# Attention in a mixture-of-experts block on one core: the scores computed once, with the queries on the partitions, and the weights transposed for the values

## The chip, the cores and the metric

One core of a Trainium2 chip runs the whole kernel. The metric is the device time of one launch in microseconds, lower is better; the median of the timed runs counts.

## The reference, cut to what matters

The input is 16 sequences of 256 tokens with 256 features, and a condition for each sequence. All is fp32.

```python
shift = silu(t) @ W_ada.T + b_ada
h = ln(x) + shift                                   # 16 x 256 x 256
qkv = (h @ Wqkv.T).reshape(b, n, 3, H, HD)          # H = 16 heads of HD = 64
q, k, v = ln(q-part), ln(k-part), v-part            # layer norm over the 64 of a head
scores = einsum('bhnd,bhmd->bhnm', q, k) / sqrt(64)
attn = softmax(scores)                              # over the 256 keys
o = einsum('bhnm,bhmd->bhnd', attn, v)
x = x + o @ Wout.T
# then: a gate over 8 experts, the best 512 of 4096 tokens for each,
# two layers of an expert with gelu between them, added back into the tokens
```

## The kernel before

**Stages.** The first stage loads and splits the weights. The attention stage goes over the 16 batches (a batch is one sequence). The last stage picks the tokens of each expert and runs the experts; the change doesn't touch it. A weight or activation that needs more than the short fp32r format is kept as a high and a low part (w_hi, w_lo, qk_hi, qk_lo, o_hi, o_lo), and a product takes three passes (`three_passes`, L487 to L489).

**Units and steps.** Two heads form a unit; a batch has eight units, and the code goes through eight steps hp = 0 to 7 for each batch. `over_batches` writes out batches -1, 0, 1, 14, 15 and 16 and loops over the rest. Each engine has its own copy of that loop with the work in an order written out by hand, and waits on semaphores that count units (u = 8 b + hp). An engine's queue is in order: what waits holds up all that is behind it.

**Work of a step, on each engine.** PE: four transpositions turn the normalised q and k (qn) of the next unit into the bank pq (L1370); a chunk (L487 to L489 into ch, 128 tokens by 512 features, six products of 512 columns) of the next batch's q, k or v, in steps 0, 1, 3, 4, 5 and 7 two of them, as CHUNKS lists; the values av of the unit before (L1392), its row sums by a product with ones (L1396), then the scores of this unit: first the row maxima are put in as negative numbers with neg_ident (L1408), then twelve products (L1417) with keys on the partitions and queries along the columns; at last a rough version of the next unit's scores with queries on the partitions, from the high parts alone, into mx (L1430), of which only the row maximum is used. Step 0 has in addition the output projection of the batch before (`wout`, 48 products), step 1 the transposition of the next input (xT), step 6 the transposition of tok and the gate.
ACT: evacuates pq into qkT (L1032, L1034), rounds it to qk_hi (L1038), evacuates chunks (raw and sq, or V), takes the exponential of the scores (L1065, 128x1024 at once), and makes the reciprocal of the row sums as exp(-ln) (L1059, L1061); rounds the result to o_hi (L1070).
DVE: the maxima of mx (L1241), the division of av by the row sums with one correction step (L1222, L1223, L1226), the sums of squares of a chunk (`head_sums`, L1187), and, twice a batch, `normalise` (four products of 512 columns, L866), and the row statistics and normalised rows of the input and of the tokens (`row_stats`, `token_rows`, `input_rows`).
POOL: the sum of the two key halves of prob (L952), qk_lo (L959), o_lo (L964), and `refine`, the last steps of the inverse square root, begun on ACT by `power_guess`.

**Banks.** Two PSUM banks ch take the chunks and the other single products in turn, in the order of `batch_slots`; the bank of a slot is free when the reader of the slot two before it has read it (`take_bank`, `bank_free`). pq and av are one bank each, mx and sc two each; mx and sc have no second copy. prob, m, qkT, qk_hi and qk_lo have two copies.

## Time and profile before

| | |
|---|---|
| median of 3 runs (lowest to highest) | 1192.31 us (1189.59 to 1192.9) |
| the profiled execution: its own time, its span | 1186.95 us, 1185.2 us |
| PE busy | 1088.4 us, 92% of the span |
| DVE, ACT, POOL busy | 793.0, 774.3, 556.1 us |
| mean granted clock of PE | 0.962 of full |

How to read it: the busy times are shares of one execution; the attention stage reaches from about 30 to about 900 us of the span, the choice of tokens to about 1000, the experts to the end. In a timeline a row gives the start, the length, the engine, the line of the code, the operation, the tile written and the tiles read, the shape and the number of instructions merged in it; brackets hold the idle time of the engine before it and what ended that time. Matmuls overlap: the length of one is more than the distance to the next.

### The profile page before, as it was taken

How to read it: one execution, taken by the hardware profiler on the slowest of the kernel's cores; microseconds unless marked ns; L12 is line 12 of the kernel's file. 1: busy time of each engine (PE TensorE's matmuls, PEld its weight loads, DVE VectorE, ACT ScalarE, POOL GpSimd, SP SyncE). 2: the span in 40 equal slices, each digit the busy share in tenths (PEclk: the TensorE clock that was granted, in tenths of full speed). 3: DMA queues.
4: the chain of work that ended last, by engine and by line, in shares of the span. 5: the costliest groups of instructions: out<-in, count | busy, mean ns of one | idle time of the engine just before them, and what ended most of it. 6: DMA issues, size and time to landing. Idle time of an engine off the chain costs nothing.

```text
span 1185.2 us, 24660 instructions
## 1 busy us (share of the span) xinstructions
PE 1088.4 (92%) x8355; PEld 841.6 (71%) x8355; DVE 793.0 (67%) x1616; ACT 774.3 (65%) x1458; POOL 556.1 (47%) x597
## 2 busy tenths in 40 slices
PE   6899999999999999999999999999994128999996
PEld 6667777777777777777777777777753026989995
DVE  5686767667675767676666757676655885777773
ACT  5787777868687878778687878787772004445541
POOL 2454545556464545455464645454561003454332
PEclk9999999999999999999999999999997567999998
DMA  5000000010100000000101000000004212554322
GB/s 177 19 10 19 19 19 19 18 35 0 35 18 18 18 18 18 18 18 18 35 0 35 18 18 18 18 9 19 11 19 161 49 57 71 150 153 126 107 26 28
DMA packets 31773, 48.60 MB, mean 41 GB/s; under 512 B 7920, under 2 KB 28528, under 8 KB 30448
## 3 DMA queue, kind: packets, MB, share of 16 engines
q1 hardware_dynamic: 25584, 39.49, 10.1%
q0 software_dynamic: 6144, 8.52, 3.9%
q8 instruction: 27, 0.44, 0.2%
q14 instruction: 18, 0.15, 0.0%
HBM read 35.29 MB, written 12.71 MB: 41 GB/s over the span
## 4 chain that ended last, share of the span: by engine, by line
PE 86%; DVE 7%; issue 2%; POOL 2%; ACT 2%; DMA 1%; SPq 0%; DVEq 0%; POOLq 0%; ACTq 0%
PE ch L487 14%; PE ch L489 12%; PE ch L488 12%; PE av L1392 10%; PE sc L1417 9%; PE sc L1408 6%; PE pq L1370 5%; PE av L1396 5%; PE mx L1430 2%; DVE hit L739 2%; PE sc L487 1%; PE sc L489 1%; PE sc L488 1%; PE ch L1444 1%; PE ch L1350 1%
## 5 line engine op out<-in xcount | busy, mean ns | idle before, releaser
L959 POOL TENSOR_TENSOR qk_lo<-qkT,qk_hi 128x512 fp32r<-128x512 f32 x128 | 169.5, 1324 | 259.4 <-ACT qk_hi L1038 236.6
L952 POOL TENSOR_TENSOR prob_sum<-prob 128x512 f32<-128x512 f32 x128 | 165.2, 1291 | 81.2 <-ACT prob L1065 81.0
L1222 DVE TENSOR_TENSOR av<-av,rec 128x256 f32<-128x256 f32 x128 | 55.1, 431 | 205.4 <-ACT rec L1061 200.5
L487 PE MATMUL ch<-w_hi,hT_lo 128*128 128x512 f32 x384 | 170.5, 444 | 1.1 <-DVE hT_lo L1215 1.1
L1241 DVE TENSOR_REDUCE m<-mx 128x4 bf16<-128x1024 f32 x128 | 155.4, 1214 | 0.0
L1065 ACT ACTIVATE prob<-sc 128x1024 f32<-128x1024 f32 x128 | 130.9, 1023 | 37.4 <-PE sc L1417 35.6
L489 PE MATMUL ch<-w_hi,hT_hi 128*128 128x512 f32 x384 | 151.7, 395 | 0.0
L488 PE MATMUL ch<-w_lo,hT_hi 128*128 128x512 f32 x384 | 151.5, 395 | 0.0
L1392 PE MATMUL av<-prob,V 128*64 128x256 f32 x1024 | 139.6, 394 | 6.3 <-DVE oT L1226 4.3
L866 DVE TENSOR_TENSOR qn<-raw,rstd 128x512 f32<-128x512 f32 x128 | 119.3, 990 | 32.7 <-POOL rstd L928 32.7
L964 POOL TENSOR_TENSOR o_lo<-oT,o_hi 128x256 fp32r<-128x256 f32 x128 | 101.1, 790 | 26.2 <-ACT o_hi L1070 26.2
L1392 PEld LDWEIGHTS av<-prob,V 128*64 128x64 f32 x1024 | 62.6, 136 | 64.5 <-issue 43.1
L1032 ACT ACTIVATE qkT<-pq,vec 128x256 f32<-128x256 f32 x128 | 71.8, 561 | 54.3 <-PE pq L1370 54.3
L582 POOL DMA_INDIRECT out<-yout,index x32 | 52.3, 1633 | 106.2 <-DVE yout L859 99.8
L627 ACT ACTIVATE yT<-ch,b_sb 128x512 f32<-128x512 f32 x64 | 44.1, 689 | 86.1 <-PE ch L489 78.9
L1187 DVE TENSOR_REDUCE ssum<-sq 128x8 f32<-128x512 f32 x128 | 87.1, 681 | 15.2 <-ACT sq L1017 13.5
L487 PEld LDWEIGHTS ch<-w_hi,hT_lo 128*128 128x128 f32 x384 | 72.2, 188 | 22.9 <-DVE hT_lo L1215 1.2
L1038 ACT ACTIVATE qk_hi<-qkT 128x512 fp32r<-128x512 f32 x128 | 80.7, 630 | 11.6
L1015 ACT ACTIVATE raw<-ch 128x512 f32<-128x512 f32 x128 | 75.1, 587 | 16.2 <-PE ch L489 14.4
L1417 PE MATMUL sc<-qk_hi,qk_lo 64*128 64x256 f32 x512 | 85.6, 330 | 0.0
L489 PEld LDWEIGHTS ch<-w_hi,hT_hi 128*128 128x128 f32 x384 | 72.4, 188 | 18.1
L1396 PE MATMUL av<-prob_sum,ones 128*64 128x256 f32 x512 | 77.8, 382 | 1.9 <-POOL prob_sum L952 1.9
(201 smaller groups left out, 2779.5 us busy)
## 6 DMA issues: line engine op xcount, KB each, us to landing
fcw<-experts SPq DMA_DIRECT2D x8, 2048.0 KB
x_sb<-x SPq DMA_DIRECT2D x16, 256.0 KB, 2.7
xr_sb<-x SPq DMA_DIRECT2D x16, 256.0 KB, 2.7
out<-tok SPq DMA_DIRECT2D x16, 256.0 KB, 2.2
rows_dram<-xh SPq DMA_DIRECT2D x16, 256.0 KB, 2.2
prob<-w_qk SPq DMA_DIRECT2D x2, 512.0 KB, 6.8
qn<-w_qk SPq DMA_DIRECT2D x2, 512.0 KB, 7.4
V<-w_vT SPq DMA_DIRECT2D x2, 512.0 KB, 7.3
```

Source lines behind the costliest of these rows:

```text
L487: nc.tensor.matmul(psum, l_lo, r_hi, start=first, stop=False)
L488: nc.tensor.matmul(psum, l_hi, r_lo, start=False, stop=False)
L489: return nc.tensor.matmul(psum, l_hi, r_hi, start=False, stop=last)
L866: return nc.vector.tensor_tensor(qn[par][:, c, :].rearrange("p (h d) -> p h d", d=HD), raw[:, c, :].rearrange("p (h d) -> p h d", d=HD), r ...
L952: nc.gpsimd.tensor_tensor(prob_sum[(hp - 1) % 2][:, :, :], pr[:, :, 0, :], pr[:, :, 1, :], ALU.add).then_inc(prob_summed, 1)
L959: nc.gpsimd.tensor_tensor(qk_lo[par][:, :], qkT[par][:, :], qk_hi[par][:, :].bitcast(F32), ALU.subtract).then_inc(lo_ready, 1)
L964: nc.gpsimd.tensor_tensor(o_lo[:, pair, :], oT[pair % 2][:, :], o_hi[:, pair, :].bitcast(F32), ALU.subtract).then_inc(o_split, 1)
L1065: nc.scalar.activation(prob[hp % 2][:, :], sc[:, :], ACT.Exp, scale=HD ** -0.5).then_inc(prob_ready, 1)
L1241: nc.vector.tensor_reduce(m[(hp + 1) % 2][:, :], mx[:, :].rearrange("p (a j) -> p a j", a=4), AX.X, ALU.max).then_inc(max_ready, 1)
L1392: nc.tensor.matmul(av[hh * HD:(hh + 1) * HD, 0:N], V[gpar][:, jt, i * P + hh * HD:i * P + (hh + 1) * HD], prob[(hp - 1) % 2][:, at:at + N] ...
L1396: ins = nc.tensor.matmul(av[hh * HD:(hh + 1) * HD, N:2 * N], ones[:, :], prob_sum[(hp - 1) % 2][:, hh, :], start=True, stop=True)
L1417: ins = nc.tensor.matmul(sc[:, at:at + N], k_part[par][rows, keys], q_part[par][rows, 0:N], start=False, stop=(k_part is qk_hi and q_part ...
```

## The change

The scores are computed once, by twelve products with the queries on the partitions and the keys along the columns, straight after the values; the rough scores, the maxima put in by neg_ident and the product with ones are gone. The scale -1/8 is folded into q (`q_vec`), so sc holds the negative scaled scores and their minimum is the exact negative maximum. DVE takes it from sc into m; ACT takes four exponentials of 256 columns with m as bias and scale -1, each of which also writes its row sum (row_sum); DVE takes the reciprocal (inverse); POOL multiplies prob by it in place (normalised). Then PE transposes the eight 128x128 blocks of prob into mx, DVE copies mx to SBUF (probT), and PE multiplies by the values. This makes a unit's values come two steps after its scores and no longer one. The k half of qkT moves from ACT to DVE, o_lo from POOL to DVE, o_hi is made from av directly. The output projection moves from slot (0, 2) to slot (1, 3); its reader on DVE, the store of tok behind it, the row statistics, `normalise` and the variance each move by a step or within their step. In steps 2 and 6 the scores stand ahead of the values.

```diff
-        out += [(0, 2, "wout", "dve"), (6, 0, "tokT", "act"), (6, 1, "gate", "dve")]
+        out += [(1, 3, "wout", "dve"), (6, 0, "tokT", "act"), (6, 1, "gate", "dve")]
...
-                        need(prob_ready, u)
-                        need(attended, u - 2)
-                        pr = prob[(hp - 1) % 2][:, :].rearrange("p (h t n) -> p h t n", h=2, t=TT)
-                        nc.gpsimd.tensor_tensor(prob_sum[(hp - 1) % 2][:, :, :], pr[:, :, 0, :], pr[:, :, 1, :], ALU.add).then_inc(prob_summed, 1)
-                    if isinstance(b, int) and b == 0 and hp == 1:
-                        refine(b, 0)
+                        need(inverse_ready, u)
+                        pr = prob[(hp - 1) % 2][:, :].rearrange("p (g n) -> p g n", n=N)
+                        r = inverse[(hp - 1) % 2][:, :].rearrange("p (g o) -> p g o", o=1).to_broadcast([P, 2 * TT, N])
+                        nc.gpsimd.tensor_tensor(pr, pr, r, ALU.mult).then_inc(normalised, 1)
...
-                    if (cur and hp > 1) or (hp == 0 and prv):
-
-                        for pair in ((hp - 2,) if hp else (UNITS - 2, UNITS - 1)):
-                            need(o_hi_ready, u - 1 if pair != UNITS - 1 else u)
-                            nc.gpsimd.tensor_tensor(o_lo[:, pair, :], oT[pair % 2][:, :], o_hi[:, pair, :].bitcast(F32), ALU.subtract).then_inc(o_split, 1)
-                    if hp == 0 and cur and not (isinstance(b, int) and b == 0):
+                    if hp == 1 and cur:
...
+                                             bias=q_vec[:, 1:2], scale=q_vec[:, 0:1]).then_inc(q_evacuated, 1)
...
+                        power_guess(b, 0)
...
-                        need(attended, u)
...
+                    if (cur and hp > 1) or (hp < 2 and prv):
+                        need(attended, u - 1)
+                        if hp == 2 and prv:
+                            need(slot_filled, through("slot", b, (1, 3)))
+                        nc.scalar.activation(o_hi[:, (hp - 2) % UNITS, :], av[:, 0:N], ACT.Copy).then_inc(o_hi_ready, 1)
+                    if ahead:
+
+                        need(qk_evacuated, u + 2)
+                        need(scored, u)
+                        nc.scalar.activation(qk_hi[par][:, :], qkT[par][:, :], ACT.Copy).then_inc(hi_ready, 1)
                     if cur:
-                        need(scored, u + 1)
-                        need(attended, u - 1)
-                        nc.scalar.activation(prob[hp % 2][:, :], sc[:, :], ACT.Exp, scale=HD ** -0.5).then_inc(prob_ready, 1)
-                    if (cur and hp > 0) or (hp == 0 and prv):
-                        need(divided, u)
-                        if hp == 1 and prv:
-                            need(slot_filled, through("slot", b, (0, 2)))
-                        nc.scalar.activation(o_hi[:, (hp - 1) % UNITS, :], oT[(hp - 1) % 2][:, :], ACT.Copy).then_inc(o_hi_ready, 1)
+                        need(max_ready, u + 1)
+                        need(prob_transposed, u - 1)
+                        need(inverse_ready, u - 1)
+                        for g in range(2 * TT):
+                            ins = nc.scalar.activation(prob[hp % 2][:, g * N:(g + 1) * N], sc[:, g * N:(g + 1) * N], ACT.Exp,
+                                                       bias=m[hp % 2][:, g:g + 1], scale=-1.0, accum_out=row_sum[hp % 2][:, g:g + 1])
+                        ins.then_inc(prob_ready, 1)
                     if live:
...
+                nc.vector.tensor_scalar(q_vec[:, :], vec[:, GQ:GQ + 2], -HD ** -0.5, None, ALU.mult).then_inc(q_vec_ready, 1)
...
+                    if (cur and hp > 1) or (hp < 2 and prv):
+
+                        need(prob_transposed, u - 1)
+                        need(attended, u - 2)
+                        nc.vector.tensor_copy(probT[:, :], mx[:, :]).then_inc(probT_ready, 1)
                     if (cur and hp > 0) or (hp == 0 and prv):
-                        need(o_split, u - 2)
-                        need(inverse_ready, u)
...
-                        nc.vector.scalar_tensor_tensor(o[:, :], av[:, N:2 * N], 2.0, o_raw[:, :], ALU.subtract, ALU.mult).then_inc(divided, 1)
-                    if hp == 3 and has_second(b):
-                        need(x_in, (b + 3) * 16)
-                        row_stats(x_sb, 0)
+
+                        need(prob_ready, u)
+                        need(normalised, u - 2)
+                        nc.vector.reciprocal(inverse[(hp - 1) % 2][:, :], row_sum[(hp - 1) % 2][:, :]).then_inc(inverse_ready, 1)
+                    if hp == 6 and nxt:
+                        normalise(b, 4)
+                    if hp in (1, 4, 5) and (cur if hp < 2 else nxt):
+                        head_sums(b, hp - 1, 1)
+                    if hp == 0 and cur:
+                        head_sums(b - 1, 7, 1)
+                    if (hp == 1 and cur) or (hp == 5 and (nxt or prv) and not last_entry):
+
+                        need(rstd_ready, through("newton", b, hp - 1) - 1)
+                        if hp == 5:
+                            nc.vector.tensor_scalar(var[:, NH:NH + 4], mv[:, :, 1], 0.5, 0.5 * EPS, ALU.mult, ALU.add)
+                        if cur if hp == 1 else nxt:
+                            need(chunk_summed, through("chunk", b, (hp - 1, 1)))
+                        ins = nc.vector.tensor_scalar(var[:, 0:NH], ssum[:, :], 0.5 / HD, 0.5 * EPS, ALU.mult, ALU.add)
+                        ins.then_inc(var_ready, 1)
+                    if (cur and nxt) or (cur and hp < UNITS - 1) or (nxt and hp == UNITS - 1):
+
+                        need(q_evacuated, u + 2)
+                        nc.vector.tensor_scalar(qkT[(hp + 1) % 2][:, N:2 * N], pq[:, N:2 * N], vec[:, GK:GK + 1], vec[:, BK:BK + 1],
+                                                ALU.mult, ALU.add).then_inc(qk_evacuated, 1)
+                    if cur:
+
+                        need(scored, u + 1)
+                        need(prob_ready, u - 1)
+                        nc.vector.tensor_reduce(m[hp % 2][:, :], sc[:, :].rearrange("p (g n) -> p g n", n=N), AX.X, ALU.min).then_inc(max_ready, 1)
                     if hp in (0, 3, 4, 7) and (cur if hp < 2 else nxt):
                         head_sums(b, hp, 0)
+                    if (cur and hp > 1) or (hp < 2 and prv):
+
+                        need(o_hi_ready, u - 1)
+                        pair = (hp - 2) % UNITS
+                        nc.vector.tensor_tensor(o_lo[:, pair, :], av[:, 0:N], o_hi[:, pair, :].bitcast(F32), ALU.subtract).then_inc(o_split, 1)
+                    if hp == 2 and prv:
+                        need(slot_filled, through("slot", b, (1, 3)))
+                        need(xr_in, b * 16)
+                        need(tok_out, (b - 1) * 16)
+                        need(xh2_ready, b - 1)
+                        nc.vector.tensor_tensor(tok[:, :, :].rearrange("p t d -> p (t d)"), xr_sb[:, :, :].rearrange("p t d -> p (t d)"),
+                                                ch[slot_bank(b, (1, 3))][:, :], ALU.add).then_inc(dve_read, 1)
...
-                        need(pre_scored, u + 2)
-                        need(scored, u)
-                        nc.vector.tensor_reduce(m[(hp + 1) % 2][:, :], mx[:, :].rearrange("p (a j) -> p a j", a=4),
-                                                AX.X, ALU.max).then_inc(max_ready, 1)
-                    if hp in (0, 3, 4, 7) and (cur if hp < 2 else nxt):
-                        head_sums(b, hp, 1)
                     if isinstance(b, int) and b < 0 and hp == 5:
                         low_parts(1, 0)
                         low_parts(1, 1)
-                    if hp == 5 and nxt:
-                        normalise(b, 4)
...
+                    if hp == 2 and has_second(b):
+                        need(x_in, (b + 3) * 16)
+                        row_stats(x_sb, 0)
+                    if hp == 3 and prv:
+
+                        need(dve_read, through("dve", b, (1, 3)))
+                        if last_entry:
+                            last_stats()
+                        else:
+                            row_stats(tok, 2)
+                    if hp == 1 and cur:
                         normalise(b, 0)
...
+            def scores(u, par):
+
+                need(lo_ready, u + 1)
+                need(prob_ready, u)
+                for it in range(TT):
+                    for q_part, k_part in ((qk_lo, qk_hi), (qk_hi, qk_lo), (qk_hi, qk_hi)):
+                        for hh in range(2):
+                            rows = slice(hh * HD, (hh + 1) * HD)
+                            at = (hh * TT + it) * N
+                            ins = nc.tensor.matmul(sc[:, at:at + N], q_part[par][rows, it * P:(it + 1) * P], k_part[par][rows, N:2 * N],
+                                                   start=(q_part is qk_lo), stop=(q_part is qk_hi and k_part is qk_hi))
+                ins.then_inc(scored, 1)
...
+                    behind = (cur and hp > 1) or (hp < 2 and prv)
+                    if behind:
+
+                        need(normalised, u - 1)
+                        need(probT_ready, u - 2)
+                        pr = prob[hp % 2]
+                        for hh in range(2):
+                            for jt in range(TT):
+                                for it in range(TT):
+                                    at = (hh * TT + it) * N + jt * P
+                                    to = (hh * TT + jt) * N + it * P
+                                    ins = nc.tensor.transpose(mx[:, to:to + P], pr[:, at:at + P], ident)
+                        ins.then_inc(prob_transposed, 1)
                     if live:
                         chunk(b, hp, 0)
                     if hp == 6 and prv:
                         bank = take_bank(b, (6, 0))
-                        need(dve_read, through("dve", b, (0, 2)))
+                        need(dve_read, through("dve", b, (1, 3)))
                         transposed(bank, tok)
-                    if (cur and hp > 0) or (hp == 0 and prv):
-
-                        need(prob_ready, u)
-                        need(divided, u - 1)
-                        i = (hp - 1) % GU
-                        gpar = ((hp - 1) // GU) % 2
+                    if cur and hp in (2, 6):
+                        scores(u, hp % 2)
+                    if behind:
+
+                        need(probT_ready, u - 1)
+                        need(o_split, u - 2)
+                        i = (hp - 2) % GU
+                        gpar = ((hp - 2) // GU) % 2
                         if i == 0:
 
-                            need(act_read, through("act", b, (1, 1)) if hp == 5 else through("act", b, (0, 0)) - 1)
-                            if isinstance(b, int) and b == 0:
-                                need(ones_ready, 2)
+                            need(act_read, through("act", b, (1, 1)) if hp == 6 else through("act", b, (0, 0)) - 1)
                         for jt in range(TT):
                             for hh in range(2):
-                                at = hh * TT * N + jt * N
-                                nc.tensor.matmul(av[hh * HD:(hh + 1) * HD, 0:N], V[gpar][:, jt, i * P + hh * HD:i * P + (hh + 1) * HD],
-                                                 prob[(hp - 1) % 2][:, at:at + N], start=(jt == 0), stop=(jt == TT - 1))
-                        need(prob_summed, u)
-                        for hh in range(2):
-                            ins = nc.tensor.matmul(av[hh * HD:(hh + 1) * HD, N:2 * N], ones[:, :], prob_sum[(hp - 1) % 2][:, hh, :],
-                                                   start=True, stop=True)
+                                at = (hh * TT + jt) * N
+                                ins = nc.tensor.matmul(av[hh * HD:(hh + 1) * HD, 0:N], V[gpar][:, jt, i * P + hh * HD:i * P + (hh + 1) * HD],
+                                                       probT[:, at:at + N], start=(jt == 0), stop=(jt == TT - 1))
                         ins.then_inc(attended, 1)
-                    if cur:
-
-                        need(prob_ready, u)
-                        need(max_ready, u + 1)
-                        need(lo_ready, u + 1)
...
-                    if ahead:
-
-                        need(hi_ready, u + 2)
-                        need(max_ready, u + 1)
...
+                    if cur and hp not in (2, 6):
+                        scores(u, hp % 2)
...
+                    if hp == 1 and prv:
+                        bank = take_bank(b, (1, 3))
+                        need(o_split, u - 2)
```

## Rows read from the trace of the kernel before

**Rows 1.** Windows and PE timeline: one batch, one step of it (start, length).
```profile
453.39:507.77 54.38, 54.38 (x426) 40.55 (x425) 36.31 (x71) 41.91 (x84) 28.86 (x33) 1.00 0.06 19
...
453.39 0.60 PE L1350 MATMUL ch<-con,tok 128*128 128x128 f32 x4
...
500.78 0.60 PE L1370 MATMUL pq<-con,qn 128*128 128x128 f32 x4
...
502.70 1.08 PE L1392 MATMUL av<-prob,V 128*64 128x256 f32 x8
503.62 0.60 PE L1396 MATMUL av<-prob_sum,ones 128*64 128x256 f32 x4
504.15 0.61 PE L1408 MATMUL sc<-neg_ident,m 128*128 128x256 bf16 x4
504.69 0.39 PE L1417 MATMUL sc<-qk_hi,qk_lo 64*128 64x256 f32 x2
...
505.50 0.40 PE L1430 MATMUL mx<-qk_hi 64*128 64x256 f32 x4
505.83 0.51 PE L487 MATMUL ch<-w_hi,hT_lo 128*128 128x512 f32 x1
...
507.34 0.60 PE L1370 MATMUL pq<-con,qn 128*128 128x128 f32 x4
507.77 0.60 PE L1350 MATMUL ch<-con,tok 128*128 128x128 f32 x4
```

**Rows 2.** Timeline of ACT and PE in the last batch and behind it.
```profile
872.24 1.02 ACT L1065 ACTIVATE prob<-sc 128x1024 f32<-128x1024 f32 x1 [0.61 <-PE sc L1417]
...
876.82 1.03 ACT L1065 ACTIVATE prob<-sc 128x1024 f32<-128x1024 f32 x1 [0.62 <-PE sc L1417]
...
890.03 0.39 PE L1417 MATMUL sc<-qk_hi,qk_lo 64*128 64x256 f32 x2
...
897.70 0.39 PE L487 MATMUL ch<-wo_hi,o_lo 128*128 128x256 f32 x1 [0.71 <-POOL o_lo L964]
```

**Rows 3.** Timeline of ACT in the same steps as rows 1.
```profile
505.71 1.03 ACT L1065 ACTIVATE prob<-sc 128x1024 f32<-128x1024 f32 x1 [0.37 <-PE sc L1417]
...
508.03 0.56 ACT L1032 ACTIVATE qkT<-pq,vec 128x256 f32<-128x256 f32 x1
508.48 0.57 ACT L1034 ACTIVATE qkT<-pq,vec 128x256 f32<-128x256 f32 x1
```

**Rows 4.** Timeline of DVE in the same batch.
```profile
459.83 0.73 DVE L1148 TENSOR_SCALAR xh<-tok,mv,rstd 128x256 f32<-128x256 f32 x2
...
490.09 0.74 DVE L1134 BATCH_NORM_STATS2 bn<-tok 128x6 f32<-128x256 f32 x2
...
505.44 0.43 DVE L1222 TENSOR_TENSOR av<-av,rec 128x256 f32<-128x256 f32 x1 [2.44 <-ACT rec L1061]
...
506.64 1.21 DVE L1241 TENSOR_REDUCE m<-mx 128x4 bf16<-128x1024 f32 x1
...
507.77 4.12 DVE L866 TENSOR_TENSOR qn<-raw,rstd 128x512 f32<-128x512 f32 x4
```

**Rows 5.** Timeline of DVE behind the attention.
```profile
906.56 0.35 DVE L721 RECIPROCAL top<-top 128x32 f32<-128x32 f32 x1
...
915.02 0.09 DVE L739 DVE_READ_ACCUMULATOR hit<-gates_upper,trial 128x1 bf16 x1
```

**Rows 6.** Timeline of POOL in the same steps.
```profile
505.00 0.75 POOL L964 TENSOR_TENSOR o_lo<-oT,o_hi 128x256 fp32r<-128x256 f32 x1
...
507.16 1.27 POOL L952 TENSOR_TENSOR prob_sum<-prob 128x512 f32<-128x512 f32 x1
```

**Rows 7.** Source view of line 866 (ns: shortest, median, longest).
```profile
L866 DVE TENSOR_TENSOR qn<-raw,rstd x128: 676/679/1785, 25.5 to 858.9; 128x512 f32<-128x512 f32 x128
```

**Rows 8.** PE timeline and a window (PE, PEld, DVE, ACT, POOL, clock), batch 0.
```profile
48.30 1.98 PE L1392 MATMUL av<-prob,V 128*64 128x256 f32 x8 [3.26 <-DVE oT L1226]
...
49.00:50.00 1.00, 1.00 (x6) 0.55 (x5) 0.91 (x3) 1.00 (x4) 0.00 (x0) 0.50 0.00 0
```

122 lines of the change are left out of this document (25 added, 97 removed).

## The prediction

> **What bounds it now.** I read the windows first. One batch of eight steps takes 54.38 us, from one transposition of tok (L1350) to the next [rows 1]. In it PE is busy all the time at the full clock, DVE 36.3 us, ACT 41.9, POOL 28.9 [rows 1]. The PE timeline of a step shows each matmul group starting where the one before it lets it: the kernel is PE-bound as long as chunks of the next batch fill the gaps. In batch 15, which has no chunks, two exponentials lie 4.58 us apart [rows 2]: there the step is set by the chain scores, exponential, values. So: what does PE do less of, and which chain or engine takes over?
>
> **PE work.** Per unit the change removes, by start to start [rows 1]: the sums by ones 0.53 us (503.62 to 504.15), the maxima put in by neg_ident 0.54 (to 504.69), the pre-scores mx 0.33 (505.50 to 505.83): 1.40. The twelve score matmuls stay (0.81), so do the value matmuls (0.92). It adds eight transpositions of prob, 128x128, fp32. Four of this kind start at 507.34 and the next four at 507.77: 0.108 us each, so 0.87 for eight. Net 0.53 us per unit, 4.2 per batch: PE work becomes 50.1 us. Bounds of the eight: 0.87, since nothing in the rows issues them faster, and 2.2 (eight times 0.27, if none overlapped: four last 0.60 [rows 1] at starts 0.108 apart, so one lasts 0.60-3x0.108 = 0.27).
>
> The Trainium skill (TensorE: Matmul & The Clock Gate, Part 4: PE-mode transpose) gives about 275 ns for one in a kernel. Taken as a cost each, this would make the eight 2.2 us, PE work 0.8 us per unit more than before instead of 0.53 less, and PE alone 100 us slower over 16 batches. The rows show the next one 0.108 us later, and the measurement decides.
>
> **New work elsewhere, per unit.** DVE loses the three divisions (0.43 each [rows 4]), about 1.2 us. It gains the copy of probT from PSUM, 1024 wide (the 1024-wide reduction takes 1.21 [rows 4]; I take 1.22), the reciprocal (0.35 for 32 columns [rows 5], four columns 0.2), the k half of qkT (0.43 for a 256-wide operation [rows 4], two columns of scalars more: 0.5) and o_lo (0.43). The reduction moves from mx to sc. Sum +2.3-1.2 = +1.1, about 9 us per batch with 36.3 there: 45. DVE is then nearly as full as PE.
> POOL loses prob_sum (1.27) and o_lo (0.75) and gains one product of 1024 columns: two rows 256 columns apart differ by 0.52 us, so 1.27+2x0.52 = 2.3, I take 2.37 [rows 6]. Bounds 2.1 (four times 0.52, nothing fixed) and 3.0 (four times 0.75).
> ACT: the 1.03 us exponential becomes four of 256 columns with a bias column and a sum. Activations of 256 columns with two scalar columns start 0.45 us apart (508.03, 508.48 [rows 3]); DVE's read of an accumulator lasts 0.085 [rows 5]. I take four times 0.48, with the last one's end 2.0 us. Bounds 1.6 (1.03 plus three times the 0.19 by which 0.45 exceeds a quarter of 1.03) and 2.6 (four times 0.57 and 0.085, nothing overlapping).
> The exponential's price is also given by the Trainium skill (ScalarE: Activation LUTs, What ACT_TABLE_LOAD costs): 186 ns plus 0.833 ns a column, 93 for a pointer operand, neighbours overlapping by 93, about 1.7 us for four without their sums. The estimate by that page would shorten the batch below by 0.3 us, 5 us in all.
> Latencies: 1.02 us from the first score matmul to a reader (504.69 to 505.71 [rows 1, 3]), 0.69 from the first of four transpositions (507.34 to 508.03), so 1.12 from the first of eight, 0.05 to 0.1 between other engines.
>
> **The new chain.** A unit's path is now: scores, DVE minimum 1.22, exponentials 2.0, reciprocal 0.2, POOL product 2.37, eight transpositions 1.12, DVE copy 1.22, values. It spans two steps. From scores to scores it is 1.02+1.27+2.05+0.24+2.44+1.12+1.30+0.92 = 10.4 us, 5.2 per step, below the 5.5 us or so of a step with two chunks. But steps 2 and 6 have none, and the queues are in order: DVE's reciprocal of unit k-1 stands behind the copy of unit k-2. I walk one batch from the start of step 2 (time 0), each queue in order, each operation at the later of its engine and its inputs.
> Step 2: q/k transpositions to 0.4, prob of unit 0 to 1.3, scores(2) to 2.2; the copy is 1.55 to 2.77, so the values wait 0.65. The reciprocal of unit 1 comes only at 2.7, its product runs 2.95 to 5.3, and PE, done at 4.2, waits 1.15 for unit 1's transpositions. Steps 3 to 5 have chunks that cover the copy; the row statistics, moved to steps 2 and 3 ahead of a copy (two readings 0.74 [rows 4], with what follows them 1.05), cost PE only 0.1 twice. Step 5 ends at 23.7.
> Step 6: the minimum of unit 5 is ready at 23.55, its exponentials at 25.6: scores(6) wait 0.2. DVE reaches the normalisation at 26.55, right behind the reciprocal that frees the product. These qn products read two SBUF tiles. Alone one takes 0.68, beside POOL up to 1.79 [rows 7]; at 507.77 four take 4.12, beginning while POOL's prob_sum runs (507.16 to 508.43) [rows 4, 6]: one waits for the other. With 2.37 of POOL in their middle, four take 2.4+2.4 = 4.8, to 31.35. Now behind them wait, on DVE, the k half of unit 7 (to 31.85), the minimum of unit 6 (33.0), o_lo and logit (33.5), xh and xh2 (two take 0.73 [rows 4], four 1.35; they meet qk_lo on POOL and end at 35.3) and the copy of unit 5 (36.5). PE had finished step 6 at 28.4; its next transpositions need qn and the k half: 31.95, a wait of 3.55. Its values wait for the copy to 36.6, another 1.8. Before, the normalisation stood last in step 5 and PE had 4 us of other work over it.
> Steps 7 and 0 run at PE's pace to 46.05. Step 1: scores(1) at 49.8, minimum to 52.05, exponentials 52.1 to 54.1. wout now takes the chunk bank of (1,1), two slots before it; ACT reads that bank only after the exponentials, at 54.6. PE had finished chunk and xT at 52.65, so wout waits 2.0. Before, wout took the bank of (0,0), long read. wout's 48 matmuls end at 60.3, DVE's second normalisation lies under them, and step 2 begins with everything ready, as assumed at 0.
> Check: waits 0.65+1.15+0.2+0.2+3.55+1.8+2.0 = 9.55, with 50.1 of work 59.7; switches between groups make up the 0.6. A batch of 60.3 is 5.9 more than 54.38.
>
> **The sum.** Fifteen such batches: +88.5. The last one runs by the chain at 5.2 instead of 4.58 for six steps: +3.7, and its last unit needs 11.5 us from scores to o_lo where it needs 7.7 now (890.03 to 897.70 [rows 2]): +3.8. Loads of weights and the part behind the attention stay. The profiled execution's own time is 1186.95 (span 1185.2): 1186.95+88.5+7.5 = 1283. The median of the runs shown is 1192.31, 0.5% above it; the forecast is not moved for that. The edits that cost nothing: q_vec and the missing memset, once, under the weight loads; the removed Ln and reciprocal exponential, since ACT waits for scores anyway; the later store of tok, SP's queue having a whole batch for it. If that cover were gone, each of them is under 0.5 us per batch.
>
> **Rivals.**
> (1) The other side: the distance of two units hides the waits and PE stays the bound: 50.1 per batch, -63, +7.5: 1131. For it: in steps 3, 4, 5, 7 and 0 the walk has PE waiting hardly at all. Against it: the step 6 block on DVE, 9.9 us from 26.55 to 36.5, over which PE has only about 4.5 us of work that needs none of it. It decides on whether waits sum to less than 3.7 us a batch, where no change is reached; the step 6 block alone is priced at 5.35.
> (2) The waits are there, but POOL's product doesn't run inside the normalisation (it starts before or after), so 2.4 and 0.6 of meeting qk_lo vanish: 57.3 per batch, 1238.
> (3) The waits make PE's clock fall too. At 48.30 the first value matmuls come after 3.26 us of idleness, eight take 1.98 instead of 1.08, and the granted clock of that stretch is 0.50, the 1.2 GHz level [rows 8]. After the 3.55 in step 6 transpositions and a chunk would take 5.4 instead of 2.8, of which the 1.8 us wait hides half: +0.9 to 1.3 per batch, 1297 to 1303.
> (4) Exponentials of 2.6 or products of 3.0: each +1.2 to 1.6 per batch, 1301 to 1307.
>
> **How the numbers follow.** Forecast as walked 0.46 (1260 to 1295), (3) or (4) 0.24, (2) 0.14, (1) 0.10 with its part-way forms, 0.06 for waits that just cancel the gain. A run within 0.3% is no difference here: the three runs before spread by that. Hence faster 0.11, same 0.04, slower 0.85. The range reaches from below (2) to (3) and (4) together: 1205 to 1330. The likeliest case is 1283.
>
> **What would show it.** Transpositions of mx by prob 0.108 us apart and 50 us of PE work a batch; otherwise the first part is wrong. Steps 2 to 3: PE's transpositions of prob released by POOL's product, over 1 us. Step 6 to 7: the q/k transpositions released by DVE over 3 us; the qn groups near 4.8 us; then values released by the copy. Step 1: the first wout matmul released by ACT's V, 2 us. DVE near 45 of 60 us. Wrong would be: a batch under 54.4, PE busy over 95% of a batch, or exponentials outside 1.6 to 2.6 us for four.

## The result, and the profile after

The changed kernel takes 1308.22 us (median of 4, 1306.09 to 1310.1), the kernel before 1190.95 us in the runs beside it: 1.0984 times as long, 95% interval 1.0956 to 1.1012. The profiled execution took 1306.09 us (span 1304.3), 119.1 us more than that of before. The forecast was 1283, in a range of 1205 to 1330.

PE is no longer busy all the time. The windows of two batches in a row, each from one transposition of tok to the next (PE, PEld, DVE, ACT, POOL busy, then clock); they answer to the first row of [rows 1]:

```profile
442.65:503.48 60.83, 52.74 (x394) 40.96 (x393) 45.37 (x77) 38.07 (x118) 27.34 (x25) 1.00 0.06 17
503.48:565.55 62.07, 55.32 (x394) 43.01 (x393) 45.36 (x77) 38.18 (x117) 27.32 (x25) 0.95 0.06 17
```

Two kinds of batches alternate: 60.83 us at the full clock, 62.07 us with a stretch at half. Thirteen of them, from 135.06 to 933.52, take 61.42 us on average; before it was 54.38 [rows 1]. DVE has 45.4 us of work, as forecast.

Step 6 and the start of step 7, in the first of the two (timeline of PE):

```profile
442.65 0.60 PE L1364 MATMUL ch<-con,tok 128*128 128x128 f32 x4
443.83 0.39 PE L1356 MATMUL sc<-qk_hi,qk_lo 64*128 64x256 f32 x2 [0.58 <-ACT prob L1058]
...
445.75 1.06 PE L1446 MATMUL ch<-wg_sb,tokT 128*128 128x8 f32 x8
449.37 0.66 PE L1383 MATMUL pq<-con,qn 128*128 128x128 f32 x4 [2.57 <-DVE qkT L1228]
449.87 1.04 PE L1396 MATMUL mx<-con,prob 128*128 128x128 f32 x8
450.66 0.48 PE L483 MATMUL ch<-w_hi,hT_lo 128*128 128x512 f32 x1
...
453.65 1.08 PE L1418 MATMUL av<-probT,V 128*64 128x256 f32 x8 [1.35 <-DVE probT L1204]
454.67 0.39 PE L1356 MATMUL sc<-qk_hi,qk_lo 64*128 64x256 f32 x2
...
455.58 0.50 PE L483 MATMUL ch<-w_hi,hT_lo 128*128 128x512 f32 x1
```

and in the second:

```profile
502.61 1.04 PE L1396 MATMUL mx<-con,prob 128*128 128x128 f32 x8
503.48 0.60 PE L1364 MATMUL ch<-con,tok 128*128 128x128 f32 x4
...
510.20 1.12 PE L1383 MATMUL pq<-con,qn 128*128 128x128 f32 x4 [2.56 <-DVE qkT L1228]
511.11 1.92 PE L1396 MATMUL mx<-con,prob 128*128 128x128 f32 x8
512.68 0.78 PE L483 MATMUL ch<-w_hi,hT_lo 128*128 128x512 f32 x1
...
515.52 1.27 PE L1418 MATMUL av<-probT,V 128*64 128x256 f32 x8
```

What to see: PE waits 2.6 us for DVE. In the first batch it then runs at speed and waits 1.35 us more for the copy; its values start at +11.00, which means 11.00 us after the start of the batch, here and below. In the second the same wait is followed by work at half speed (eight transpositions 1.92 instead of 1.04 us, window 511.48:512.48 at clock 0.50), so there is no second wait, but the values come at +12.04. The cause on DVE and POOL (their timelines):

```profile
504.82 0.17 DVE L1209 RECIPROCAL inverse<-row_sum 128x4 f32<-128x4 f32 x1
505.62 4.07 DVE L862 TENSOR_TENSOR qn<-raw,rstd 128x512 f32<-128x512 f32 x4 [0.63 <-POOL rstd L924]
509.62 0.53 DVE L1228 TENSOR_SCALAR qkT<-pq,vec 128x256 f32<-128x256 f32 x1
...
528.97 1.31 DVE L1223 TENSOR_SCALAR var<-ssum 128x32 f32<-128x32 f32 x1
...
534.90 2.50 DVE L862 TENSOR_TENSOR qn<-raw,rstd 128x512 f32<-128x512 f32 x4 [2.70 <-POOL rstd L924]
```
```profile
505.45 1.89 POOL L947 TENSOR_TENSOR prob<-prob,inverse 128x1024 f32<-128x1024 f32 x1
```

Four qn take 4.07 us with the product inside them and 2.50 without; the difference, 1.57, is most of the product's 1.89. The `var` of 32 columns takes 1.31 here, where it meets a product; the shortest of its kind takes 0.17. The other waits of PE in a batch:

```profile
534.57 0.38 PE L483 MATMUL ch<-wo_hi,o_lo 128*128 128x256 f32 x1 [2.30 <-ACT V L1008]
...
543.22 1.08 PE L1418 MATMUL av<-probT,V 128*64 128x256 f32 x8 [0.41 <-DVE probT L1204]
...
545.28 1.09 PE L1396 MATMUL mx<-con,prob 128*128 128x128 f32 x8 [0.39 <-POOL prob L947]
...
548.14 0.65 PE L1418 MATMUL av<-probT,V 128*64 128x256 f32 x4 [0.37 <-DVE probT L1204]
```

PE's own work fell less than forecast. The seven waits of the batch of 60.83 us add up to 7.97 us; what is left, 52.9 us, is 1.5 less than the 54.38 of before, not 4.2. In the lines above the values take 1.02 us to the start of the scores (453.65 to 454.67) and the scores 0.91 to the start of the chunk (454.67 to 455.58); before it was 0.92 and 0.81 [rows 1].

The 119.1 us, cut at the transpositions of tok (first 135.06 us after, 127.11 before; last 1019.96 and 902.06):

| stretch | before | after | more |
|---|---|---|---|
| start to the first transposition of tok | 127.1 | 135.1 | 8.0 |
| 13 batches | 707.0 | 798.5 | 91.5 |
| the next, into batch 15 | 48.0 | 56.7 | 8.7 |
| last units, wout | 20.1 | 29.7 | 9.7 |
| the rest | 283.1 | 284.3 | 1.2 |

### The profile page after: what moved, and what is told of

The parts are those of the page before. It is cut to its first block, busy times and chain, and to the rows that moved or that the text cites. A ratio compares the mean times of both kernels' runs of the same rounds, so it can differ in the third digit from the quotient of the medians.

```text
span 1304.3 us, 23806 instructions
## 1 busy us (share of the span) xinstructions
PE 1092.4 (84%) x7843; PEld 873.6 (67%) x7843; DVE 937.3 (72%) x1744; ACT 714.8 (55%) x1970; POOL 532.6 (41%) x468
## 4 chain that ended last, share of the span: by engine, by line
PE 60%; DVE 19%; issue 11%; ACT 6%; POOL 1%; DMA 1%; DVEq 0%; ACTq 0%; SPq 0%; POOLq 0%
PE ch L483 10%; PE av L1418 9%; PE ch L485 8%; PE ch L484 8%; PE sc L1356 6%; PE mx L1396 6%; DVE probT L1204 5%; ACT prob L1058 3%; PE pq L1383 3%; DVE qn L862 2%; DVE bn L1123 1%; DVE hit L735 1%; DVE m L1234 1%; PE sc L483 1%; PE sc L485 1%
## 5 line engine op out<-in xcount | busy, mean ns | idle before, releaser
L947 POOL TENSOR_TENSOR prob<-prob,inverse 128x1024 f32<-128x1024 f32 x128 | 242.7, 1896 | 383.9 <-DVE inverse L1209 383.7
L1058 ACT ACTIVATE prob<-sc,m 128x256 f32<-128x256 f32 x512 | 235.5, 476 | 88.8 <-DVE m L1234 88.7
L1204 DVE COPY probT<-mx 128x1024 f32<-128x1024 f32 x128 | 156.5, 1223 | 102.1 <-PE mx L1396 100.9
L1234 DVE TENSOR_REDUCE m<-sc 128x4 f32<-128x1024 f32 x128 | 156.0, 1218 | 97.4 <-PE sc L1356 97.3
L1418 PE MATMUL av<-probT,V 128*64 128x256 f32 x1024 | 145.1, 406 | 35.5 <-DVE probT L1204 33.5
L1396 PE MATMUL mx<-con,prob 128*128 128x128 f32 x1024 | 144.3, 287 | 6.2 <-POOL prob L947 6.1
L1396 PEld LDWEIGHTS mx<-con,prob 128*128 128x128 f32 x1024 | 124.5, 149 | 11.0 <-POOL prob L947 10.8
L1022 ACT ACTIVATE qkT<-pq,q_vec 128x256 f32<-128x256 f32 x128 | 75.3, 588 | 83.6 <-PE pq L1383 83.6
L1383 PE MATMUL pq<-con,qn 128*128 128x128 f32 x512 | 83.2, 288 | 40.4 <-DVE qkT L1228 39.4
L1058 ACT ACTIVATION_READ_ACCUMULATOR prob<-sc,m 128x1 f32 x512 | 106.6, 208 | 0.0
```

The costliest lines, as they stand in the source:

```text
L947: nc.gpsimd.tensor_tensor(pr, pr, r, ALU.mult).then_inc(normalised, 1)
L1058: ins = nc.scalar.activation(prob[hp % 2][:, g * N:(g + 1) * N], sc[:, g * N:(g + 1) * N], ACT.Exp, bias=m[hp % 2][:, g:g + 1], scale=-1.0 ...
L1204: nc.vector.tensor_copy(probT[:, :], mx[:, :]).then_inc(probT_ready, 1)
L1234: nc.vector.tensor_reduce(m[hp % 2][:, :], sc[:, :].rearrange("p (g n) -> p g n", n=N), AX.X, ALU.min).then_inc(max_ready, 1)
L1383: ins = nc.tensor.transpose(pq[:, at * P:(at + 1) * P], qn[gpar][:, c, i * P:(i + 1) * P], ident)
L1396: ins = nc.tensor.transpose(mx[:, to:to + P], pr[:, at:at + P], ident)
```

## The experiments

All are edits of the changed kernel, timed against the kernel before. A period is the distance from one transposition of tok to the next.

**Four single causes.** Where is the wait of wout, does the block in step 6 cost by its order, and what does the product cost, on POOL, on ACT, and not at all?

First run, wout and xT change places:

```diff
-        out += [(1, 3, "wout", "dve"), ...
+        out += [(1, 2, "wout", "dve"), ...
-        out += [(1, 2, "xT", "act")]
+        out += [(1, 3, "xT", "act")]
```

> wout and xT change places in step 1: wout takes the chunk bank of (1,0), long read, and xT the one of (1,1). Theory (the 2.3 us wait of wout is a wait for that bank, and it lies on PE's path): the wait goes, while hT and its two parts now come behind wout and hold the copy of step 2 by about 0.6 us. About 1.7 us less per batch, 14 batches: 1308 to 1284 (1278 to 1292). Rival (the batch is set by a chain over DVE and POOL, and PE waits somewhere anyway): what is saved at wout comes back in steps 2 and 3, at most 5 us gained, 1303 or more.

Measured 1283.43 us, ratio 1.0766 (1.0736 to 1.0796). The wait is gone, wout starts 2.9 us earlier in its batch, and 1 us of that goes to the copy of step 2, which PE now awaits 1.38 us instead of 0.41. The wait lay on PE's path, as the theory had it. The gain came although the clock got worse: step 7 runs at half clock for a while in every one of the 13 batches now, and in 7 of them in the changed kernel.

Second run, normalise behind k half and minimum:

```diff
-                    if hp == 6 and nxt:
-                        normalise(b, 4)
...
                         nc.vector.tensor_reduce(m[hp % 2][:, :], sc[:, :]...).then_inc(max_ready, 1)
+                    if hp == 6 and nxt:
+                        normalise(b, 4)
```

> On DVE, in step 6, the normalisation of qn moves behind the k half of unit 7 and the minimum of unit 6. Theory (the step 6 block costs by what it holds up): the exponentials of unit 6 start at about 507.3 instead of 511.3, the product of POOL is nearly over when qn begins; the q/k transpositions start 0.4 us earlier or, if the four qn meet qk_lo on POOL, up to 1 us later, the copy and the values 0.5 to 1 us earlier, and fewer batches lose the clock: 0.5 to 1.5 us per batch, 1285 to 1300. Rival (only the length of the DVE queue between gate and the transpositions counts, in whatever order): within 5 us of 1308.

Measured 1323.85 us, ratio 1.1127 (1.1097 to 1.1156): worse by 16, which neither had. PE timeline:

```profile
512.57 0.60 PE L1364 MATMUL ch<-con,tok 128*128 128x128 f32 x4
...
520.00 1.11 PE L1383 MATMUL pq<-con,qn 128*128 128x128 f32 x4 [3.26 <-DVE qn L862]
...
524.97 1.08 PE L1418 MATMUL av<-probT,V 128*64 128x256 f32 x8
```

The exponentials of unit 6 did come 3.8 us earlier within the batch (+4.02 against +7.83), and nobody was waiting for them. The transpositions wait for the last of qn and k half, and now the minimum stands before it too: +7.43 instead of +6.72, mostly at half clock.

Third run, the whole product on ACT:

```diff
-                        nc.gpsimd.tensor_tensor(pr, pr, r, ALU.mult).then_inc(normalised, 1)
...
                         nc.scalar.activation(qk_hi[par][:, :], qkT[par][:, :], ACT.Copy).then_inc(hi_ready, 1)
+                    if (cur and hp > 0) or (hp == 0 and prv):
+                        need(inverse_ready, u)
+                        pr = prob[(hp - 1) % 2]
+                        for g in range(2 * TT):
+                            ins = nc.scalar.activation(pr[:, g * N:(g + 1) * N], pr[:, g * N:(g + 1) * N], ACT.Copy,
+                                                       scale=inverse[(hp - 1) % 2][:, g:g + 1])
+                        ins.then_inc(normalised, 1)
```

> The product of prob by the inverse sums moves from POOL to ACT, as four activations of 256 columns with a column as scale (about 1.8 us), ahead of the exponentials of the next unit, where ACT waits 1.26 us for the minimum. Theory (DVE and POOL hold each other up): the four qn of step 6 take about 2.5 us instead of 4.07, the small var operations 0.1 to 0.2 instead of 1.3 to 1.4, PE waits about 1.0 instead of 2.56 in step 6 and hardly loses its clock; ACT's exponentials come 0.5 to 0.8 us later. Net about 2 us less per batch: 1278 (1265 to 1290). Rival (ACT's queue is the tight one once it carries 14 us more per batch): 1308 or more.

Measured 1364.09 us, ratio 1.1448 (1.1418 to 1.1478): the rival. Locally the theory holds (DVE, then PE):

```profile
468.01 2.47 DVE L862 TENSOR_TENSOR qn<-raw,rstd 128x512 f32<-128x512 f32 x4
```
```profile
470.99 0.66 PE L1384 MATMUL pq<-con,qn 128*128 128x128 f32 x4 [0.44 <-DVE qkT L1229]
473.25 1.97 PE L1397 MATMUL mx<-con,prob 128*128 128x128 f32 x8 [1.60 <-ACT prob L1051]
```

qn 2.47, the wait 0.44. But the product stands on ACT behind qk_hi, which waits for DVE's k half, and ahead of the exponentials: PE waits 1.60 for it in step 7, its clock falls there, and the chain comes back later: the transpositions of step 3 wait 2.10 and wout 3.10. Period 64.85.

Fourth run, the product cut to 4 columns (rows left unnormalised):

> The product of prob by the inverse sums is cut to 4 columns: the rows stay unnormalised. It takes 0.25 us or less on POOL instead of 1.89. Theory (the product costs where it lies inside the normalisation, and in step 3): qn 2.5 instead of 4.07, var not held, the 0.39 wait in step 3 gone, fewer clock falls: about 3 us less per batch, 1262 (1250 to 1275). Rival (DVE's own work in step 6 sets the wait, whatever POOL does): at most 0.5 us per batch, 1300 or more.

Measured 1250.91 us, ratio 1.0505 (1.0475 to 1.0536), at the lower end of the theory's range, period 57.95, with the clock at 1.00 in step 7 of every batch but the last. Its DVE:

```profile
480.22 2.46 DVE L862 TENSOR_TENSOR qn<-raw,rstd 128x512 f32<-128x512 f32 x4
```

So the product costs 57 us where it stands, though POOL is busy 41% of the span; and without it the kernel is still 60 us slower than before. The wait of 0.39 in step 3 is gone, but the one for the copy behind it grew from 0.37 to 0.97; wout still waits 1.74.

**The clock, the block in step 6, a split.** Fifth run, rstd first:

```diff
+                    if hp == 5 and (nxt or prv) and not (isinstance(b, int) and b == B):
+                        refine(b, 4)
                     if (cur and nxt) or ...:
...
                         nc.gpsimd.tensor_tensor(qk_lo[par][:, :], ...).then_inc(lo_ready, 1)
-                    if hp == 5 and (nxt or prv) and not (isinstance(b, int) and b == B):
-                        refine(b, 4)
```

> On POOL, in step 5, the four operations that make rstd go ahead of qk_lo instead of behind it. Theory (PE's wait in step 6 is a wait for the end of DVE's qn and k half, us for us): rstd is ready at about 503 instead of 505.5, qn begins 0.67 us earlier, the product of POOL 0.45 earlier, so the q/k transpositions come 0.5 to 0.7 us earlier in each batch, and where the shorter idle stretch keeps the clock up, 1 us more: 10 to 18 us less than 1308, 1290 to 1298. Rival (the meeting with POOL sets the end of qn, whenever it begins; or scores(6) now wait for qk_lo, 1.3 us later): no gain, 1305 or more.

Measured 1308.8 us, ratio 1.0985 (1.0951 to 1.1019): no gain, as the rival had it. Sixth run, the gap filled, behind the gate:

```diff
+                    if hp == 6 and cur:
+                        for k in range(22):
+                            nc.tensor.transpose(mx[:, 0:P], con[:, 0:P], ident)
```

> 22 transpositions of the identity into mx (free then, results unused) are put behind the gate matmuls of step 6, so that PE works through most of its 2.56 us wait. Theory (in 6 of 13 batches the idle stretch also drops the clock to half for 6 us, which costs 1.24 us a batch): the clock is 1.00 in every batch, the period 60.8 instead of 61.4, about 8 us less in all: 1300 (1297 to 1303). Rival (the 0.6 us by which the mean batch exceeds 60.8 has another cause): 1306 to 1310, with clock falls gone or not.

Measured 1303.47 us, ratio 1.0932 (1.0904 to 1.096), between the two. The gain of 5 us is hardly clear of the noise: this interval and that of the changed kernel (1.0956 to 1.1012) touch. The profiled execution is the slowest of its six, 1307.1 us, and its 13 batches take 61.41 us on average, as in the changed kernel. The clock of step 7 is 1.00 in all its batches with chunks, and still periods of 60.8 and 62.2 alternate. The reason for that stands elsewhere; PE timeline and a window of it:

```profile
225.94 0.58 PE L483 MATMUL ch<-wo_hi,o_lo 128*128 128x256 f32 x1 [2.29 <-ACT V L1008]
226.32 0.41 PE L484 MATMUL ch<-wo_lo,o_hi 128*128 128x256 f32 x1
```
```profile
226.00:227.00 1.00, 1.00 (x5) 1.00 (x6) 0.73 (x2) 0.80 (x2) 0.14 (x1) 0.50 0.00 0
```

Now wout, behind its own 2.3 us wait, runs its first 3 us at half clock in every second batch, and takes 7.35 us instead of 5.86. That also explains the fifth run: its transpositions do come 0.62 us earlier (+6.10), and in the batch set against the 60.83 one wout again takes 7.35. Over 13 batches its clock is at half for 75 us, and for 48 in the changed kernel. Two waits of about 2 us or more in a batch offer the clock two places to fall; closing or shortening the one in step 6 brought falls at the other, where the changed kernel had none.

Seventh run, the rows later (`hp == 6` becomes `hp == 7` for `token_rows` and `input_rows`):

> The rows xh and xh2 that DVE computes in step 6 (1.02 and 0.73 us) move to the end of step 7, behind the copy of unit 5. Theory (the values of step 7 wait 1.35 us for the copy, which stands behind these rows, in batches at the full clock; in batches at half clock the copy is in time): about 1.1 us less in 7 or 8 of 15 batches: 1300 (1296 to 1304). Rival (what holds DVE in step 6 is qn and the minimum alone; the rows hold steps 7 and 0 just as much where they are now): within 3 us of 1308.

Measured 1325.96 us, ratio 1.1122 (1.1084 to 1.1159): worse by 18. The values stay at +11.0 to +12.0, since step 7 is at half clock in every batch but the first, a new wait of 0.36 us for the copy appears in step 0, and wout takes 7.3 us.

Eighth run, half of the product on ACT, half on POOL:

> POOL multiplies the first two of the four 256-column pieces of prob (about 0.95 us instead of 1.89), ACT the other two (0.85 us) behind qk_hi, where it waits 1.26 us for the minimum. Theory (the cost of the product goes by its length on POOL, and ACT has room for 0.85 us but had none for 1.7): half of what leaving the product out gave, 1280 (1272 to 1290), qn of step 6 near 3.2 us. Rival (any product on ACT, in order ahead of the exponentials, puts the chain back more than it saves): 1308 or more.

Measured 1310.92 us, ratio 1.0996 (1.096 to 1.1031): no gain again. The four qn take 3.31 us, the values of step 7 come at +9.52 instead of +11.00, and the clock is full there in every batch with chunks. But in step 3 PE waits for ACT's half, which stands behind qk_hi (ACT, then PE), and wout is at half clock:

```profile
546.17 0.89 ACT L1058 ACTIVATE prob<-prob,inverse 128x256 f32<-128x256 f32 x2
```
```profile
547.16 1.06 PE L1406 MATMUL mx<-con,prob 128*128 128x128 f32 x8 [1.34 <-issue]
```
```profile
534.01 0.58 PE L484 MATMUL ch<-wo_hi,o_lo 128*128 128x256 f32 x1 [2.23 <-ACT V L1009]
534.39 0.42 PE L485 MATMUL ch<-wo_lo,o_hi 128*128 128x256 f32 x1
```

The 1.34 us are put down to no releaser, but they end 0.1 us behind ACT's half (547.06). This is the third run's fault at half its size.

**Both waits at once.** After eight runs the theory was: each repair is taken back as long as the other long wait stands. The fifth, sixth and eighth runs fit it; the first doesn't, since it kept 25 us with the wait of step 6 in place. Ninth, PE's part of the edit, wout behind the scores of step 2:

```diff
-                    if hp == 1 and prv:
-                        bank = take_bank(b, (1, 3))
...
                     if cur and hp in (2, 6):
                         scores(u, hp % 2)
+                    if hp == 2 and prv:
+                        bank = take_bank(b, (1, 3))
...
```

> wout moves on PE from the end of step 1 to step 2, behind the q/k and prob transpositions and scores(2); on ACT o_hi(0) goes behind the exponentials of unit 2. Theory (three waits of steps 2 and 3, 0.41, 0.39 and 0.37 us, and the 2.3 us for the bank are all work of other engines that could lie under wout's 5.9 us): the only wait left there is about 1 us of scores(2) for the exponentials of unit 1; the first chunk of step 3 starts 3.0 us earlier, and wout no longer loses the clock: 1308 to 1266 (1258 to 1275). Rival (these waits are slack of a chain over POOL and DVE that runs on below wout): the waits come back in steps 3 to 5, 1285 or more.

Measured 1289.14 us, ratio 1.0812 (1.0791 to 1.0832), in the rival's range, though 19 us less than the changed kernel. wout starts without a wait and takes 5.95, and the first chunk of step 3 starts 1.67 us earlier in its batch, in a batch that had lost 1 us at step 7. But in step 3 the values then wait 1.83 us for the copy: a wait came back where the rival had it. The clock of step 7 is at half in two batches of three, and in the third it falls behind this new wait (PE timeline):

```profile
598.39 1.78 PE L1433 MATMUL av<-probT,V 128*64 128x256 f32 x8 [1.84 <-DVE probT L1207]
```

Tenth, step 7 alone, PE's part of the edit:

```diff
+                    if live and hp == 7:
+                        chunk(b, hp, 0)
                     if ahead:
...
                         ins.then_inc(prob_transposed, 1)
                     if live:
-                        chunk(b, hp, 0)
+                        chunk(b, hp, 1 if hp == 7 else 0)
```

> Step 7 alone: PE makes chunk (7,0) ahead of the q/k transpositions and chunk (7,1) ahead of the values; DVE copies the gate's logits ahead of the minimum and the rows xh and xh2 go to the end of step 7; rstd ahead of qk_lo as in the fifth run. Theory (PE's idleness of 2.6 and 1.4 us is filled by 2.8 us of chunk work that depends on neither, and the copy no longer stands behind the rows): scores(7) end 3.5 us earlier in a batch, of which wout's clock fall may take back 1.5: 1273 (1258 to 1285). Rival (what the rows delay in steps 7 and 0 now costs, as in the seventh run, +17): 1300 or more.

Measured 1284.96 us, ratio 1.0785 (1.0766 to 1.0804). The scores of step 7 come at +9.98 instead of +12.02, and step 0 begins at +10.88 instead of +14.43, the 3.5 us expected; then step 0 waits 1.60 for the copy, and wout at half clock (periods 59.1 and 60.6) takes the rest.

Eleventh, both:

> The ninth and tenth together, and rstd ahead of qk_lo in step 1 as well. Theory (no wait over 1.3 us is left in a batch, so the clock never falls, and PE is again the bound at 50 to 51 us of work and 4 us of waits): period 54.5 to 56 us, 1308 - 14 x 5.9 = 1225 (1210 to 1235), the last batch unchanged. Rival (DVE, with 45 us of work in a strict order, becomes the bound near 57): 1250 or more.

Measured 1241.08 us, ratio 1.041 (1.0394 to 1.0427). Alone the two gave 19 and 23 us, together 67. Two things lie in the 25 us of difference. The eleventh has a third edit that neither had, rstd ahead of qk_lo in step 1: DVE's qn waits 0.18 us for rstd there and 2.72 in the ninth, and the wait for the copy in step 3 is 0.97 instead of 1.83. That is 0.86 us a batch, about 11 us in 13 batches as an estimate; this edit wasn't run alone. The rest goes with the clock, which is never at half in the 13 batches, and was for 58 us of them in the ninth run and 27 in the tenth. So part of each gain, though not all of the 25 us, is kept only where the other has taken the long wait away. A batch of it:

```profile
415.06:472.02 56.96, 52.64 (x395) 40.85 (x394) 46.23 (x77) 38.38 (x118) 27.77 (x25) 1.00 0.06 18
```

Clock 1.00 through the batch, waits of 1.58, 0.97, 0.60, 0.58 and 0.44 us left. It is 6 us above the upper end of what was expected: the 1.58 us in step 0 were not counted, though the tenth run had shown them (1.60).

Twelfth, these five waits too:

> The eleventh run, and four more changes of order: the product is split as in the eighth run, but ACT's half goes ahead of qk_hi, where ACT is idle in step 6 (2.47 us) and step 2 (2.77); on DVE the reciprocal goes behind the var operation in steps 1 and 5, so that POOL's product doesn't hold var (1.30 and 1.41 us against 0.17); the rows xh and xh2 stand between k half and minimum in step 7; the statistics of x ahead of o_lo in step 2, where DVE idles 2.9 us. Theory (PE's waits left in a batch of the eleventh, 0.58, 0.44, 1.58, 0.60 and 0.97 us, each have a cover of idle time on the engine that causes them): 2.2 to 2.8 us less per batch, period near 54.4, which is that of the kernel before; 1241 - 36 = 1205 (1195 to 1218), still above 1191 because the last batch and its end, without chunks, stay longer by about 14 us. Rival (the split costs on ACT in the steps with chunks, as in the eighth run): 1230 or more. That it beats the kernel before: only if the last batch gains too.

Measured 1203.9 us, ratio 1.0113 (1.0091 to 1.0135).

```profile
399.81:454.42 54.61, 52.60 (x394) 40.84 (x393) 43.57 (x77) 44.48 (x133) 21.26 (x25) 1.00 0.07 19
```

The period is 54.61 us, 0.23 more than before; over 13 batches that is 3 us. Most of the rest is the last batch, where there are no chunks to fill PE: from the next to last transposition of tok to the last 30.5 us, and 20.1 before; the stretch ahead of it is 50.5, and 48.0 before. Which of the four changes gave how much wasn't isolated. No version beats the kernel before; this one is 1.1% slower, with an interval clear of 1.

## Why the prediction was right, and where its sizes were off

Direction, mechanism and range held; the median lies 25 us above the likeliest value. That the batch at full clock came within 0.5 us of the forecast is luck: PE's work was put 2.1 us too low and its waits 1.6 us too high. Step by step:

- PE work. Forecast were 50.1 us a batch and 0.6 for switches between groups; measured are 52.9, as the result shows. The forecast took all of the distance from the ones to the next group (0.53) and from mx to the next (0.33) as saved. Part of it is the change to another kind of product: instruction by instruction, in both kernels, the last value products stand 0.31 us ahead of the scores or neg_ident, and 0.21 ahead of their own kind. This change now stands behind the values and behind the scores, 0.10 us each, 1.6 us a batch; the remaining half microsecond is spread over the other groups. So the sign of 50 us of PE work a batch wasn't met. The eight transpositions of prob take 0.87 us from their start to the next work (502.61 to 503.48), as forecast. That a transposition lasts 275 ns (the Trainium skill, TensorE: Matmul & The Clock Gate, Part 4: PE-mode transpose) agrees with the trace's 0.27 as a length, but it isn't what one adds.
- The exponentials, on ACT:

```profile
502.58 0.48 ACT L1058 ACTIVATE prob<-sc,m 128x256 f32<-128x256 f32 x1
502.94 0.21 ACT L1058 ACTIVATION_READ_ACCUMULATOR prob<-sc,m 128x1 f32 x1
503.03 0.48 ACT L1058 ACTIVATE prob<-sc,m 128x256 f32<-128x256 f32 x1
...
504.28 0.23 ACT L1058 ACTIVATION_READ_ACCUMULATOR prob<-sc,m 128x1 f32 x1
```

They start 0.45 us apart, and the last sum is read 1.93 us after the first start; forecast 2.0. The forecast took its 0.45 from activations with two scalar columns and let the sums add nothing. The third run has activations of the same size with one scalar column and no sum (copies, on ACT):

```profile
471.51 1.69 ACT L1051 ACTIVATE prob<-prob,inverse 128x256 f32<-128x256 f32 x4
473.11 0.45 ACT L1059 ACTIVATE prob<-sc,m 128x256 f32<-128x256 f32 x1
```

They start 0.40 us apart. If a copy and an exponential cost the same, each sum adds about 0.05, though its read lasts 0.21, and the second column that the exponentials don't have cost as much: the forecast was right for the wrong reason.
- POOL's product: forecast 2.37, measured 1.89, outside the lower bound of 2.1. It was scaled from operations with two full tiles as inputs; in the eighth run 512 columns of this product, with its broadcast input, take 1.04, and two full tiles of 512 columns 1.27. The waits that hang on it were over-forecast with it.
- The waits of a batch, forecast and as the timeline's brackets give them at full clock: values step 2 0.65 and 0.41; transpositions step 3 1.15 and 0.39; steps 3 to 5 0.2 and 0.37; scores(6) 0.2 and 0.58; q/k transpositions 3.55 and 2.57; values step 7 1.8 and 1.35; wout 2.0 and 2.30. Sum 9.55 and 7.97. A bracket is short of what a wait costs from start to start (in the sixth run the fillers begin at +4.01, and the transpositions of the changed kernel at +6.72: 2.71 for a bracket of 2.57), since it begins when the last product has left PE. Every place was as named, with the releaser named; the signs of over 1 us at POOL's product and over 3 us at the q/k transpositions weren't met in size (0.39 and 2.57). The batch is 60.83, forecast 60.3, by the two errors said above.
- The other step that failed by size is the sum's assumption that PE stays at full clock; rival (3) had it at 0.9 to 1.3 us a batch. It is 1.04 at the values of step 7 and 1.24 over the batch, but only in every second batch, 7 of 13.
- The sum: 119.1 measured, 96 forecast. Of the 23: 13 times 0.53 for the full-clock batch, 7; the falls, 798.5 - 13 x 60.83, 8; the first stretch 8.0 against 5.9, 2; the last two stretches 18.4 against 5.9 + 7.5, 5, where PE runs at clock 0.50 (998 to 1014 us); the rest of the kernel, 1.
- Rival (2), the product outside the normalisation, was priced at 57.3 us a batch and 1238, with the product still made. It fell by the 4.07 us of qn, which has the product inside. Its price was too low besides: with no product at all the fourth run takes 57.95 a batch and 1251.
- Rival (1) fell by the waits named against it, and its 50.1 isn't there to be had either: the twelfth run has 1.8 us of waits left in a batch (0.20, 0.42, 0.47 and 0.71) and takes 54.6, so PE's work is 52.8. By this estimate the change would save 1.6 us a batch without any wait, not 4.2.

Still open: why the clock falls at one 2.3 to 2.6 us wait and not at another of the same length. The runs show the alternation, and falls at a second place when the first wait is closed or shortened; the length of the wait alone doesn't decide, and the rule behind it wasn't isolated.

## What to carry to other kernels

A group of products that is taken away doesn't save all of the distance to the next group: the change of kind that stood behind it moves to its neighbour. When PE is the bound and its clock can fall, two long waits are not two separate costs. Repair of one can be worth 25 us (first run) or nothing (fifth) while the other stands, so try them together before giving up on either, and run each edit alone too if you want to know what it gave. Ask of a blocked queue what is waited for at its end, not what stands in it: pulling the minimum ahead of the normalisation freed work nobody needed and delayed the one thing PE wanted. And a large matmul group with no dependence on the current unit (wout, a chunk) is cover: put it where the other engines' chain is long.

## What the runs showed of the hardware

- Some DVE operations on SBUF wait out a POOL operation, even tiny ones, and others don't. `var` was held (1.31 us for 32 columns, 1.41 for 4), and so were `xh` (0.70 us beside qk_lo, 0.40 alone) and qn. The sums of squares ssum, from SBUF to SBUF as well and 120 of the 128 beside a POOL operation, and the copy from PSUM weren't. The source view (ns: shortest, median, longest):

```profile
L1223 DVE TENSOR_SCALAR var<-ssum x33: 168/181/1311, 22.4 to 987.2; 128x32 f32<-128x32 f32 x33
```
```profile
L1176 DVE TENSOR_REDUCE ssum<-sq x128: 654/676/689, 18.9 to 958.1; 128x8 f32<-128x512 f32 x128
```
```profile
L1204 DVE COPY probT<-mx x128: 1206/1225/1226, 48.1 to 1009.0; 128x1024 f32<-128x1024 f32 x128
```

- POOL's product of 128x1024 with a broadcast operand takes 1.89 us, and that of 128x512 1.04 (eighth run). The difference of two full SBUF tiles of 512 columns (qk_lo) takes 1.28.

```profile
L948 POOL TENSOR_TENSOR prob<-prob,inverse x128: 1038/1040/1399, 38.5 to 1005.5; 128x512 f32<-128x512 f32 x128
```

- After a wait of 2.3 to 2.6 us PE ran at the 1.2 GHz level for 3 to 6 us, in some batches and not in others with the same wait. It did so behind 1.84 us too (ninth run), and at the 1.60 us in step 7 of the third run, 0.44 us of another wait just ahead of it. The 13 batches of the eleventh run, with waits of at most 1.66 us, and of the fourth, with 1.74, were at 1.00 throughout.
